# A new order of the windowed attention's steps on all engines, and of the passage from it into the experts

### What is the reference?

```python
h = concat([patches @ W.T + b, txt], axis=1)              # 128 x 93 x 64
h = h + attention(layernorm(h), ...)
h = h + experts(layernorm(h), ...)                        # 8 experts of 256, exact gelu, top 2
h = h + time_mixing(layernorm(h), ...)
h = h + shared_and_gated_mlps(layernorm(h), ...)          # 4 experts, top 2

def attention(x, ...):                                    # windows of W = 64, H = 8 heads of HD = 8
    xw = pad(x, to 128 tokens).reshape(Bv, nW, W, Cv)     # 93 tokens: a full window, and 29 with 35 pads
    q, k, v = split(xw @ qkv_w + qkv_b)
    attn = softmax(einsum('bwihd,bwjhd->bwhij', q, k) * HD ** -0.5)
    out = einsum('bwhij,bwjhd->bwihd', attn, v)
    return (out @ proj_w + proj_b)[:, :93]
```

### What does the change do?

The scores are issued in three parts with a semaphore each, and the gathering in two. The order of `steps` in the attention is new on all four engines, and some pieces run one or two groups further ahead (queries and keys, statistics). The inverse sums, spread over features, are turned by transposes in place of products with the identity. The share of the other padded keys is added by one operation of VectorE; before, ScalarE computed a further exponential, which the sum then took in as one more column. The passage into the experts has no preparing steps any more: the pieces of the first expert groups are called singly between the last steps of the attention, the first four expert products among them, and several splits of weights move into the expert steps. The banks of the later stages are renumbered. The core of the diff (the other parts of it are semaphores by part, banks, and what the functions return):

```diff
 
...
-        def scores(g, p):
+        def scores(g, p, q):
             if not exists(g):
                 return
             pe.wait_ge(s_q, 4 * g + 4)
+            pe.wait_ge(s_km[q], g + 1)
+
+            wait(pe, s_sub[q], g)
+            nc.tensor.matmul(bank[S[q]][:, :], qd[:, p, q, 0:2 * WIN],
+                             km[:, p, q, :, 0:WIN], start=True, stop=True).then_inc(s_s[q], 1)
+
+        def window_scores(g, p):
+            if not exists(g):
+                return
+            pe.wait_ge(s_q, 4 * g + 4)
+            pe.wait_ge(s_km[0], g + 1)
+            pe.wait_ge(s_km[1], g + 1)
+
+            wait(pe, s_sub[2], g)
             for q in range(2):
-                pe.wait_ge(s_km, 2 * g + q + 1)
-
-                wait(pe, s_sub, 3 * (g - 1) + q + 1)
-                nc.tensor.matmul(bank[S0 + q][:, :], qd[:, p, q, 0:2 * WIN],
-                                 km[:, p, q, :, 0:WIN], start=True, stop=True).then_inc(s_s, 1)
-            wait(pe, s_sub, 3 * g)
-            for q in range(2):
-                last = nc.tensor.matmul(bank[SW][q * WIN:(q + 1) * WIN, 0:HEADS * W1K],
+                last = nc.tensor.matmul(bank[S[2]][q * WIN:(q + 1) * WIN, 0:HEADS * W1K],
                                         qd[:, p, q, 2 * WIN:2 * TP],
                                         km[:, p, q, :, WIN:T + 1], start=True, stop=True)
-            last.then_inc(s_s, 1)
+            last.then_inc(s_s[2], 1)
 
...
@@ -735,22 +745,28 @@
             o = bank[O][:, 0:GB * TP].rearrange("p (b t) -> p b t", b=GB)
             for part in range(3):
                 out = o[:, 2 * part:2 * part + 2, 0:WIN] if part < 2 else o[:, :, WIN:TP]
-                last = nc.tensor.matmul(out, rx[:, p, part, :], k.c("ident"), start=True, stop=True)
+                last = nc.tensor.transpose(out, rx[:, p, part, :], k.c("ident"))
             last.then_inc(s_rt, 1)
 
...
+        def gather_windows(g, p):
+            if not exists(g):
+                return
+            pe.wait_ge(s_ve[1], 4 * g + 4)
+            pe.wait_ge(s_pe[2], g + 1)
+            o = bank[O][:, 0:GB * TP].rearrange("p (b t) -> p b t", b=GB)
             for q in range(2):
                 for j in range(2):
...
-        def steps(i, p):
-            queries_keys(i + 2, p)
-            turn_probs(i, p, 0)
-            turn_probs(i, p, 1)
+        def steps(i, p, meanwhile=None):
+            q = 1 - p
+            columns(i + 3, q)
             turn_inverses(i, p)
-            values(i + 1, 1 - p)
+            project(i - 1, q)
+            queries_keys(i + 3, q)
             turn_probs(i, p, 2)
-            project(i - 1, 1 - p)
+            if meanwhile:
+                meanwhile()
             gather(i, p)
+            scores(i + 2, p, 1)
+            gather_windows(i, p)
+            values(i + 2, p)
             piece = quarter(i)
             if piece:
 
-                pe.wait_ge(s_pe, 3 * i + 3)
+                pe.wait_ge(s_pe[2], i + 1)
                 em.multiply(pe, piece, bank[TA], columns_of_piece(piece))
-            scores(i + 2, p)
+            turn_probs(i + 1, q, 1)
+            window_scores(i + 2, p)
+            scores(i + 2, p, 0)
             if piece:
                 em.turn(pe, piece, bank[TA][:, 128:256], columns_of_piece(piece))
-            columns(i + 3, 1 - p)
+            turn_probs(i + 1, q, 0)
...
         def exps(g, p, part):
             if not exists(g):
                 return
-            act.wait_ge(s_sub, 3 * g + part + 1)
+            act.wait_ge(s_sub[part], g + 1)
             e = e0[:, p, part, :, :] if part < 2 else e1[:, p, :, 0:W1K]
-            if part == 2:
-                nc.scalar.activation(e1[:, p, :, W1K], e1[:, p, :, W1Q], ACT.Exp, bias=others[:, :],
-                                     scale=SCALE).then_inc(s_pad, 1)
-                act.wait_ge(s_pad, g + 1)
-            nc.scalar.activation(e, e, ACT.Exp, scale=SCALE).then_inc(s_exp, 1)
+            nc.scalar.activation(e, e, ACT.Exp, scale=SCALE).then_inc(s_exp[part], 1)
...
         def steps(i, p):
+            q = 1 - p
             piece = quarter(i)
+            n.high_by_scalar(act, i + 3, q)
             place_keys(i + 2, p)
+            place_values(i + 1, q)
+            copy_probs(i, p, 1)
             copy_probs(i, p, 0)
-            n.high_by_scalar(act, i + 3, 1 - p)
-            copy_probs(i, p, 1)
+            columns(i + 3, q)
             copy_inverses(i)
-            exps(i + 1, 1 - p, 0)
+            exps(i + 1, q, 2)
+            exps(i + 1, q, 1)
+            exps(i + 1, q, 0)
             copy_probs(i, p, 2)
-            place_queries(i + 2, p)
-            exps(i + 1, 1 - p, 1)
             if piece:
                 em.bias(act, piece, bank[TA], columns_of_piece(piece))
-            place_values(i + 1, 1 - p)
-            exps(i + 1, 1 - p, 2)
+            place_queries(i + 3, q)
             if piece:
                 em.copy(act, piece, bank[TA][:, 128:256], columns_of_piece(piece))
-            columns(i + 3, 1 - p)
-            if isinstance(i, int) and NG - 5 <= i < NG:
-                em.large_weights(act, (i - NG + 5) * em.PART)
+            if isinstance(i, int) and NG - 6 <= i < NG - 2:
+                em.large_weights(act, (i - NG + 6) * em.PART)
...
         def steps(i, p):
-            mask_keys(i + 2, p)
-            n.low(pool, i + 3, 1 - p)
-            n.root(pool, i + 4, p)
+            mask_keys(i + 2, p, 1)
+            mask_keys(i + 2, p, 0)
+            n.root(pool, i + 5, 1 - p)
+            n.low(pool, i + 4, p)
             spread_inverses(i + 1, 1 - p)
 
...
+        def other_pads(g, p):
+
+            if not exists(g):
+                return
+            dve.wait_ge(s_sum2, 2 * g + 1)
+            nc.vector.scalar_tensor_tensor(sm[:, p, 2, :], e1[:, p, :, W1Q], float(PADS - 1), sm[:, p, 2, :], ALU.mult,
+                                           ALU.add).then_inc(s_sum2, 1)
...
-        def steps(i, p):
+        def steps(i, p, meanwhile=None):
             q = 1 - p
-            if isinstance(i, int) and i + 4 == 8 // GB:
-
+            second = isinstance(i, int) and i + AHEAD_STATS == 8 // GB
+            if second:
+
+                n.scale(dve, i + 4, p)
                 em.arrived(dve, 0)
+            n.stats(dve, i + 6, p)
+            inverses(i, p)
+            n.aggregate(dve, i + 5, q, (2,))
+            n.aggregate(dve, i + 6, p, (0,))
             normalise(i - 1, q)
-            n.scale(dve, i + 3, q)
+            maxima(i + 1, q, 2)
+            if not second:
+                n.scale(dve, i + 4, p)
             maxima(i + 1, q, 0)
-            n.stats(dve, i + 4, p, (0, 1))
+            less_max(i + 1, q, 2)
+            less_max(i + 1, q, 1)
             less_max(i + 1, q, 0)
-            maxima(i + 1, q, 1)
-            n.stats(dve, i + 4, p, (2, 3))
-            less_max(i + 1, q, 1)
-            maxima(i + 1, q, 2)
-            n.aggregate(dve, i + 4, p, (0,))
-            less_max(i + 1, q, 2)
-            n.aggregate(dve, i + 4, p, (1,))
-            n.centre(dve, i + 4, p)
-            n.aggregate(dve, i + 4, p, (2,))
+            add(i - 1, q)
+            if meanwhile:
+                meanwhile()
+            sums(i + 1, q, 2)
+            n.aggregate(dve, i + 6, p, (1,))
+            n.centre(dve, i + 5, q)
+            sums(i + 1, q, 1)
             sums(i + 1, q, 0)
-            add(i - 1, q)
-            sums(i + 1, q, 1)
-            sums(i + 1, q, 2)
-            inverses(i + 1, q)
-            if isinstance(i, int) and NG - 4 <= i:
+            other_pads(i + 1, q)
+            maxima(i + 2, p, 1)
+            if isinstance(i, int) and i == NG - 5:
+                em.gate_weights(dve)
+            if isinstance(i, int) and NG - 4 <= i < NG - 2:
                 em.low_of_large(dve, (i - NG + 4) * em.PART)
-                if i == NG - 3:
-                    em.gate_weights(dve)
-                if i == NG - 2:
-                    em.mix_weights(dve)
-                if i == NG - 1:
-                    em.small_weights(dve)
-                if i == NG:
-                    em.split_mixed(dve)
 
...
+            if isinstance(g, int) and g == 0 and c == 4:
+
                 pe.wait_ge(n.before.added, NG)
             if c % 4 == 0:
 
                 wait(pe, s_part, E0 * g + 2 * j - 2)
             for s in range(2):
-                last = nc.tensor.matmul(of_pair(YB + j % 2)[s * D:(s + 1) * D, e, :], w2[:, c, :],
+                last = nc.tensor.matmul(of_pair(YB[j % 2])[s * D:(s + 1) * D, e, :], w2[:, c, :],
                                         hid[:, c % RING, s * HALF:(s + 1) * HALF], start=c % 2 == 0, stop=c % 2 == 1)
...
         def _(pe):
-            (head, a), e, (t, columns, keys_values, receptances, sums), m = (stage.tensor(pe) for stage in stages)
+            ((head, a, project), (e, e_columns, e_logits, e_weights, e_first), (t, columns, keys_values, receptances, sums), m) = (
+                stage.tensor(pe) for stage in stages)
```

(140 more changed lines are left out.)

167 lines of the change are left out of this document (94 added, 73 removed).

### What does the profiler show before the change?

The page is one execution under the profiler, slowest core; times in us unless marked ns, Lnnn a source line. Parts: engine busy times, 40 slices in busy tenths (PEclk is TensorE's granted clock), DMA queues, the critical chain, the costliest instruction groups (busy, mean ns, idle before and its releaser), DMA issues.

```text
span 1023.5 us, 39386 instructions
## 1 busy us (share of the span) xinstructions
PE 938.1 (92%) x12228; PEld 735.9 (72%) x12228; DVE 846.6 (83%) x3264; ACT 782.3 (76%) x1971; POOL 499.2 (49%) x1010
## 2 busy tenths in 40 slices
PE   3599888888897999999999999998999999999997
PEld 1266666666665889999999999987888666666664
DVE  0878999998997688888788888878999888888884
ACT  1388888888895687877888888888889677777774
POOL 1566666666662223233332333336888444444442
PEclk9599999999997899999999999998999999999999
DMA  5800000000000222222223222220000000000000
GB/s 200 267 17 10 2 1 0 0 0 0 0 2 1 64 85 68 61 71 80 61 61 89 62 61 79 74 63 2 1 0 0 3 17 14 14 15 15 15 16 20
DMA packets 17988, 41.15 MB, mean 40 GB/s; under 512 B 5190, under 2 KB 8806, under 8 KB 17126
## 3 DMA queue, kind: packets, MB, share of 16 engines
q1 hardware_dynamic: 17344, 40.17, 13.4%
q10 hardware_dynamic: 576, 0.13, 0.1%
HBM read 36.34 MB, written 3.43 MB: 39 GB/s over the span
## 4 chain that ended last, share of the span: by engine, by line
PE 68%; ACT 13%; issue 8%; DVE 7%; DMA 1%; DVEq 1%; POOL 1%; ACTq 0%; SPq 0%; POOLq 0%
PE bank L1323 16%; PE bank L1340 16%; PE bank L1835 5%; PE bank L656 5%; PE bank L1814 3%; PE bank L1845 2%; PE bank L722 2%; ACT a_q L823 2%; PE bank L1589 2%; PE bank L1564 2%; ACT m_wt L1256 1%; ACT a_e L852 1%; PE bank L1107 1%; PE bank L1880 1%; PE bank L447 1%
## 5 line engine op out<-in xcount | busy, mean ns | idle before, releaser
L1396 ACT ACTIVATE e_hidden<-bank,consts 128x372 f32<-128x372 f32 x512 | 264.6, 568 | 72.8 <-PE bank L1323 69.4
L1340 PE MATMUL bank<-e_hidden,consts 128*64 128x186 f32 x2048 | 210.9, 322 | 0.0
L1323 PE MATMUL bank<-x_columns,w_hi 128*64 128x372 f16 x1024 | 170.8, 323 | 0.0
L1323 PE MATMUL bank<-x_columns,w_lo 128*64 128x372 f16 x1024 | 170.4, 323 | 0.0
L1340 PEld LDWEIGHTS bank<-e_hidden,consts 128*64 128x64 f32 x2048 | 156.7, 137 | 7.0
L358 POOL TENSOR_TENSOR norm_parts<-normed,norm_parts 93x256 f16<-93x256 f32 x128 | 86.6, 677 | 117.2 <-DVE norm_parts L340 113.4
L270 POOL TENSOR_TENSOR var_eps<-variances,eps 93x4 f32<-93x4 f32 x96 | 31.3, 326 | 229.3 <-DVE variances L258 229.1
L1441 DVE SCALAR_TENSOR_TENSOR e_weighed<-bank,consts,e_weights 128x186 f32<-128x186 f32 x192 | 70.1, 407 | 45.0 <-PE bank L1340 42.6
L232 DVE BATCH_NORM_STATS2 stats<-residual 93x6 f32 (+1 forms) x512 | 86.5, 209 | 20.5 <-DMA residual<-tokens 19.8
L274 POOL TENSOR_TENSOR rstd<-var_eps,neghalf 93x4 f32<-93x4 f32 x96 | 97.2, 1012 | 7.5
L914 POOL TENSOR_TENSOR a_kmask<-a_k,consts 128x752 f32<-128x752 f32 x64 | 91.9, 1455 | 6.1 <-ACT a_k L812 5.6
(11 more groups left out here) (228 smaller groups left out, 2636.7 us busy)
## 6 DMA issues: line engine op xcount, KB each, us to landing
e_weights<-weights_by_expert SPq DMA_DIRECT2D x128, 186.0 KB, 3.6
pixels<-in_x SPq DMA_DIRECT2D x4, 1536.0 KB, 8.5
out<-residual SPq DMA_DIRECT2D x32, 93.0 KB
residual<-in_txt SPq DMA_DIRECT2D x2, 1232.0 KB
consts<-in_f SPq DMA_DIRECT2D x1, 2418.5 KB, 23.3
weights_by_expert<-e_wt SPq DMA_DIRECT2D x64, 5.8 KB
consts<-in_f SPq DMA_DIRECT2D x1, 500.5 KB, 3.9
residual<-tokens SPq DMA_DIRECT2D x12, 32.0 KB, 2.1
```

The costliest lines, as they stand in the source:

```text
L1323: last = nc.tensor.matmul(bank[HB + c % AHEAD][s * D:(s + 1) * D, 0:N], w[:, c * 128 + s * D:c * 128 + (s + 1) * D], xt[:, p, 0:N], start= ...
L1340: last = nc.tensor.matmul(of_pair(YB + j % 2)[s * D:(s + 1) * D, e, :], w2[:, c, :], hid[:, c % RING, s * HALF:(s + 1) * HALF], start=c % ...
L1396: nc.scalar.activation(hid[:, c % RING, :], bank[HB + c % AHEAD][:, 0:N], ACT.Gelu, bias=b1[:, c:c + 1], scale=1.0 / WS0).then_inc(s_g, 1)
```

### What were the times without the change?

| what | value |
|---|---|
| median of three runs | 1024.62 us |
| the profiled execution, its own time | 1025.28 us |
| its span in the trace | 1023.5 us |
| busy share TensorE, VectorE, ScalarE, GpSimd | 92%, 83%, 76%, 49% |
| chain that ended last: TensorE, ScalarE, VectorE | 68%, 13%, 7% |
| attention's steady steps, in the trace | about 70 to 310 us |
| experts' steady steps, in the trace | from about 340 us on |

### What did the forecast say?

VectorE was taken to set the attention's step at 8.05 us. From 1024.6 us, less 14 for the attention's steps and 10 for the passage, plus 1 at the start, came about 1001 us, range 988 to 1014.

### Did it help?

Change in run time: -1.5%.

The changed kernel took 1007.76 us, the median of four runs (999.83 to 1013.05), against 1025.67 us for the kernel before beside it. The ratio is 0.9851, with a 95% interval of 0.9816 to 0.9887: 18 us less.

A forecast was written before the change was run, and what follows sets the result against it.

The forecast's parts named there:

- -14 us from the attention's steps: Attention: a step of 8.05 us against 8.57, 0.5 us less over some 28 full steps, about 14 us.
- -10 from the passage into the experts: Way into the experts, 310.2 to 334 us: earlier expert choice, filled last steps and moved weight splitting save 10 us.
- +1 at the start: Start of the kernel: the longer lead of the statistics may cost 1 us.
- 8.05 us: Attention step: VectorE's busy 7.85 us plus an estimated 0.2 for the padding sums, with little idle.
- the wait for the last exponential: Attention, VectorE: 8.7 us over fourteen steps, nearly all of its idle time; most of it goes.
- VectorE sets the step: Attention: TensorE's floor falls to about 7.1 us, ScalarE loses its padding exponential, and VectorE is the limit at 8.05.
- the 0.43 that the prediction took from the rows: Attention, TensorE: turning the spread inverses by transposes in place of products saves 0.43 us per step.
- 28 equal steps: Attention: the saving of 0.5 us a step was counted over some 28 full steps.
- a longer cycle between engines: Attention: inverses through GpSimd to TensorE and back through scores; step 9.0 us, kernel about 1030; slower given 0.05.
- the weight splits can move into the expert steps: Expert steps: TensorE sets the pace there, so weight splitting moves in; part of the passage's 10 us.

### Why was the prediction right or wrong?

The prediction was 1001 us, with a range of 988 to 1014 and 0.9 for faster; the kernel took 1007.76 us, 0.9851 of before. The direction and the range held. The sum had -14 us from the attention's steps, -10 from the passage into the experts and +1 at the start. The traces, cut into steps at ScalarE's copy of each group's turned inverses, show -23.0 in 21 steady steps, +10.4 in four steps that carry a piece of the image embedding, +2.8 in the last five, -8.6 in the passage and -1.5 at the start. The total came near by luck: the steady steps gained more than was forecast, and steps that the sum took as equal to them lost.

**The main cause of the gain is the new order of the attention's steps.** Together with the cheaper operations it took a steady step from 8.53 to 7.44 us. With the transposes and the padding sums alone, in the old order, the step stayed at 8.53 us and the kernel took 1017.26 us, 0.9961 of before. With the new order and the padding sums but without the transposes, the step took 7.78 us: the order is needed for the whole gain, and 0.75 of the 1.09 us came without the transposes. The order without the padding sums was not tried. The chain of the kernel with the two operations alone goes round from scores to scores in 8.52 us, through ScalarE's copies and TensorE's query and key products. Neither operation is on this ring, apart from ScalarE's copy of the turned inverses. The chain before had passed through both in every fourth step, so there was more than one ring of that length. The new order opens them: VectorE was busy 119.81 of 120 us after, 108.32 before.

**The steady step was mis-sized.** The prediction took VectorE's 7.85 us of busy time in a window of 8.60 us, added 0.2 for the padding sums, and got 8.05 us; measured was 7.44. VectorE's busy time per step (total over the number of steps in 120 us) was 7.70 us before and 7.43 after, although the padding operation of 0.149 us came in. So 0.15 us of the miss came from taking the busy time of one window of 8.60 us, which is more than a step, and 0.05 from the padding sums. For the rest, the shorter operations explain only a part. Two small sums over the statistics, which read two inputs in SBUF, had taken 347 and 334 ns and took 175 and 212, mostly where GpSimd awaits the inverses. But the scaling of the norm, of the same kind, grew from 539 to 718 ns. Records that follow each other without a gap overlap by about 75 ns, and VectorE hardly has a gap any more, so its busy time per step fell more than the sum of its durations. This is read from the traces; no run tried it alone. VectorE's busy time still holds waiting: three of every four steady steps took 7.2 to 7.3 us and the fourth 8.0 to 8.2, after a scaling that was held for 1.35 to 1.42 us by GpSimd's masks. Of VectorE's 11.7 idle us in 120 before, the wait for the last exponential was 8.7, the larger part and not nearly all.

**That VectorE sets the step was right by a hair only.** In the changed kernel VectorE was busy 59.95 of 60 us and TensorE 58.97. With products in place of the transposes in the new order, TensorE was busy 59.66, VectorE 58.84, and the step took 7.78 us. So the transposes are worth 0.34 us a step there, near the 0.43 that the prediction took from the rows; in the old order, with the padding sums beside them, they gave nothing. On the kernel's time that run (1009.42 us, 0.9885 of before) does not stand clear of the changed kernel.

**The four steps with a piece of the image were not in the sum.** The prediction counted 28 equal steps; these four went from 9.5 to 12.1 us. In the new order the piece is turned at the end of TensorE's step, and ScalarE, in order, copies it before it prepares what TensorE needs at the head of the next. Between 60 and 100 us TensorE was busy 34.16 of 40 us (37.72 before), and its granted clock was 0.91 of full, a mean of its two levels of 1.2 and 2.4 GHz. With the piece in the middle of the step, and VectorE's operations on two SBUF inputs put behind GpSimd's masks, the four steps took 9.70 us on average at a clock of 1.00, and the kernel 994.78 us, 0.9719 of before. What each of the two moves was worth is not told apart. Placing the values ahead of the copy alone brought 11.25 us. Moving the piece alone, to a slightly earlier place, brought 12.10: VectorE operations were then held for up to 4.33 us, and VectorE waited up to 2.9 us for the first scores. Its one step without such a hold took 10.02 us. The prediction had named a longer cycle between engines as its strongest risk, but through the inverses and in every step; it came through the piece's copy and in four.

**The last five steps lost 2.8 us in a trace with two held operations, which the sum did not have.** Variance operations of about 0.1 us took 4.07 and 4.13 us while GpSimd spread inverses and masked keys without a gap. With them behind the residual addition they took 0.37 us, and the five steps 43.8 us in place of 48.6, in a single run. This does not show that the later place helped: in four kernels that changed other things and left these operations where they were (products in place of the transposes, the values ahead, the piece moved in two ways), they took 0.09 to 0.31 us, and the five steps 44.1 to 47.7. In all five kernels another operation with two SBUF inputs was held for 3.69 us. So the new order brings the two engines together here, and which operation is hit differs from kernel to kernel. The Trainium skill, "GPSIMD Engine Reference", section 8, Key points, names this contention; the trace agrees, with these numbers.

**The passage came out near the forecast.** 10 us were predicted and 8.6 measured, from the last copy of inverses to the first product of the second expert layer (11.6 us before, 3.0 after). The prediction read its term from a stretch that also holds most of the attention's last two steps; from the start of these to that product it is 32.3 us before and 22.3 after. The figure is not firm: with the values or the piece of the image moved, which leaves this code as it is, it was 28.0 us, since the held operation of 3.69 us begins just ahead of them and the granted clock fell to 0.73 to 0.77 in the first of the two steps. That the weight splits can move into the expert steps at little cost was right as well: from that product to the end it took 687.9 us before and 688.7 after. Which of the moved pieces gave the 8.6 us was not tried. The start took 1.5 us less up to the second group, not 1 us more.

### What carries over to other kernels?

When every engine is 85 to 90% busy, look for the ring that sets the step in the chain of waits, and ask of each changed operation whether it is on it: an operation off the ring, or on one of two rings of the same length, gives nothing until the order is changed, and then the fullest engine counts. List the steps that carry extra work and trace their rings apart, since an in-order engine that copies something produced last in a step holds up all that stands behind the copy. Busy time can hold waiting, so compare an operation's duration with its shortest one before it goes into a floor. And before a stall is put down as cured by a move, look whether it is also gone in kernels that did not make the move.

### What did the runs show of the hardware?

A VectorE operation on 4 or 8 numbers in each partition, with both inputs in SBUF, took 4.07 to 4.33 us in three places where it began while GpSimd went from one instruction to the next without a gap; it ended with GpSimd's last mask. In other kernels the same variance operation, begun in the same place beside the same gapless work, took 0.31 us and ended with the one GpSimd instruction beside it. In the steady steps it took 0.09 to 0.15 us. What decides is open.

Idle time on TensorE also came back as clock, but not each time. With the piece moved to the middle and VectorE held, TensorE was busy 1.19 of 4 us from 96 to 100 us; then 24 products of the piece took 2.50 us, in a stretch with a granted clock of 0.50. In two of the other three steps they took 1.53 us, in the third 2.21. Yet from 82 to 84 us TensorE did nothing, and the clock from 84 to 86 us was 1.00.
